# A two-layer local-attention kernel on eight cores: merged first load, a weight load issued by ACT's queue, reordered loads, 62 dummy products, a new static order

## The chip, the cores and the metric

The kernel runs on all 8 cores of one Trainium2 chip (two dies of four cores). Each core computes two of the sixteen sequences; nothing is exchanged between cores. The metric is the device time in microseconds (us) of the slowest core. Before the change the median of 3 runs is 120.89 us (120.79 to 120.97).

## The reference

```python
xn = _layernorm(x, axis=-1)                      # x: (16, 256, 128) float32
s = _L0_attn_ref(xn, w_dec_attn, w_out, b_out)   # one causal attention over 256 tokens ("dec")
g = _silu(_L0_ffn_ref(xn, wqkv, ...))            # two layers, below
x = x + s * g

def _layer(x, wqkv, qs, ksc, wo, lg, lb, w1, b1, w2, b2):
    h = shift_token(x)                           # second half of the features moved by one token
    q, k, v = split(h @ wqkv)                    # 8 heads of 64
    q = l2norm(q) * qs ; k = l2norm(k) * ksc
    q, k = rotary_xpos(q, k)
    o = local_attention(q, k, v)                 # windows of 64, looking one window back
    x = x + o @ wo
    h = layernorm(shift_token(x)) * lg + lb
    a, g = split(h @ w1 + b1)
    return x + (a * gelu(g)) @ w2 + b2
```

## The kernel before

A core holds its two sequences of 256 tokens as four tiles of 128 tokens (128 partitions by 128 features). With two layers there are eight passes, numbered n = 0 to 7 (n = 4 to 7 are the second layer); `u` is the tile. Every engine runs its own instruction list, and semaphores hold the lists together. What stands where in a list is decided by one table of numbers, `ORDER`: each step of each pass has a rank, and `in_order` sorts an engine's steps by rank. An engine takes its instructions strictly in that order, so a step that waits holds up all behind it.

The loads are all issued by SP's queue, in the order written in the code: the first two tiles of x, the identity matrix, then for layer 0 the weights of k and of q (`load_wqkv(0)`, `load_wqkv(1)`), the rotation tables (`rotate`), the weights of v (`load_wqkv(2)`), the tensors of the "dec" attention, the other two tiles of x, and the rest.

The opening of a core, with the lines of before:

- `in_stats`, `in_norm` (DVE, L758 and L753) with `inverse_std` (POOL, L444 and L446): layer norm of a tile of x.
- `x_transpose` (PE, L984): the tile is transposed against the identity; `token_shift` (ACT, L559 to L563) copies it out with the shift as `hT_hi`, and `hT_rest` (DVE, L779) makes the remainder `hT_lo`.
- `round_weights` (ACT, L547) rounds a 128x512 weight block into `wqkv_hi`; the remainder `wqkv_lo` is made by DVE for k and q (`split_first`, L769) and by POOL for v (`split_weights`, L454). Pass 0 of `k_project` or `q_project` is three products: L997, L1000, L1002.
- `k_square`, `q_square` (ACT) feed the norms; `k_inverse`, `q_inverse` (POOL, four small instructions each, L461 to L467) invert them; `q_sum`, `q_norm`, `k_sum`, `k_norm` (POOL, L482 to L501, 128x512 each) finish q and k with the rotation.
- `keep_busy` (PE, L964) is a product of zeros, 128x256 in bf16, that nothing reads: 50 of them stand between the first products.

The first layer's norms and rotations of all four tiles run through POOL; later the attention, the output product and the two-matrix feed-forward part follow on PE, ACT and DVE.

Of the kernel before, what the change touches and what calls it, by code (L numbers as in the profile page):

```python
# [8 lines left out]
ALU = mybir.AluOpType  # L9
ACT = mybir.ActivationFunctionType  # L10
AXX = mybir.AxisListType.X

CORES = 8
# [37 lines left out]
        "keep_busy": [1, 2, 3, 4, 5, 6, 7, 8, 9, 11, 12, 13, 15, 16, 17, 18, 20, 23, 26, 27, 28, 29, 30, 32, 34, 35,  # L51
        40, 41, 42, 44, 46, 47, 55, 56, 57, 59, 60, 62, 72, 73, 74, 81, 83, 98, 99, 111, 112, 113, 115, 135],
        "x_transpose": [22, 39, 92, 110, 280, 330, 403, 455],
        "k_project": [50, 101, 140, 198, 286, 337, 414, 463],
        "q_project": [48, 76, 121, 156, 290, 342, 417, 466],
        "dec_tokens": [66, 152],
        "dec_query": [64, 131],
        "v_project": [84, 106, 164, 253, 302, 372, 430, 501],
        "dec_scores": [93, 177],
        "dec_transpose": [116, 194],  # L60
        "q_transpose": [118, 160, 210, 260, 346, 393, 472, 511],
        "dec_context": [125, 207],
        "k_transpose": [136, 173, 221, 283, 361, 410, 481, 519],
        "scores": [146, 182, 230, 312, 380, 441, 490, 536],
        "p_transpose_even": [161, 201, 249, 349, 400, 476, 508, 549],
        "p_transpose_odd": [168, 217, 255, 351, 407, 478, 513, 553],
        "apply_values": [188, 240, 296, 369, 421, 493, 524, 561],
        "output": [213, 266, 333, 398, 456, 516, 545, 578],
        "shift": [223, 275, 341, 404, 468, 541, 559, 584],
        "norm_transpose": [239, 294, 356, 420, 507, 558, 585, 599],  # L70
        "up": [246, 251, 264, 300, 305, 309, 363, 366, 376, 424, 426, 437, 522, 526, 531, 562, 567, 576, 590, 592,
        602, 604, 607, 610],
        "down": [271, 317, 389, 445, 539, 587, 613, 617],
        "keep_busy_late": [566, 621, 622, 624],
        "round_weights": [31, 38, 54, 228, 232, 265],
        "token_shift": [25, 43, 97, 114, 282, 332, 408, 458],
        "k_square": [61, 109, 147, 216, 292, 344, 419, 474],
        "dxw_copy": [75, 165],
        "q_square": [52, 90, 137, 191, 297, 348, 434, 469],
        "dq_copy": [68, 148],  # L80
        "dec_masks": [70],
        "v_copy": [94, 133, 183, 279, 306, 377, 450, 532],
        "win_masks": [122],
        "dec_exps": [104, 187],
        "dpT_copy": [120, 200],
        "q_copy": [124, 167, 214, 276, 350, 405, 477, 515],
        "k_copy": [141, 178, 225, 287, 365, 416, 485, 523],
        "exps_even": [155, 193, 243, 335, 395, 461, 500, 543],
        "exps_odd": [159, 203, 247, 339, 399, 465, 506, 548],
        "p_copy_even": [169, 219, 269, 354, 411, 480, 518, 552],  # L90
        "p_copy_odd": [174, 222, 272, 357, 415, 482, 521, 557],
        "tanh": [293, 577],
        "o_copy": [208, 262, 328, 391, 438, 512, 537, 575],
        "norm_copy": [241, 298, 360, 422, 517, 560, 588, 601],
        "gelu": [257, 259, 268, 303, 310, 314, 370, 373, 382, 429, 432, 442, 525, 530, 535, 568, 571, 580, 596, 603,
        606, 609, 612, 615],
        "silu_tanh": [564, 593, 619, 626],
        "in_stats": [10, 21, 71, 77],
# [12 lines left out]
        "dec_add": [150, 212],
        "max_even": [151, 189, 238, 326, 388, 452, 495, 540],
        "max_odd": [154, 192, 242, 331, 392, 459, 499, 542],
        "x_add": [218, 273, 338, 402, 464, 520, 550, 583],
        "ffn_stats": [226, 281, 343, 409, 471, 547, 569, 586],
        "ffn_norm": [235, 289, 353, 418, 504, 555, 579, 597],
        "hidden": [261, 263, 270, 304, 313, 316, 374, 383, 384, 431, 436, 443, 528, 533, 538, 572, 581, 582, 598,
        605, 608, 611, 614, 616],
        "ffn_add": [278, 324, 396, 451, 544, 591, 618, 623],
        "half_answer": [546, 594, 620, 627],  # L120
        "gated_sum": [574, 600, 625, 628],
        "inverse_std": [14, 24, 78, 87, 231, 284, 347, 413, 479, 551, 573, 589],
        "split_weights": [63, 254, 267, 291],
        "k_sum": [117, 158, 195, 258, 301, 371, 427, 509],
        "k_inverse": [102, 149, 204, 248, 329, 397, 453, 502],
        "q_inverse": [95, 142, 185, 236, 334, 379, 460, 492],
        "q_sum": [67, 134, 170, 215, 307, 368, 444, 484],
        "q_norm": [107, 153, 190, 244, 340, 385, 467, 496],
        "k_norm": [126, 163, 209, 277, 352, 401, 473, 514],
        "add_b2": [274, 288, 345, 406, 470, 554, 556, 595],  # L130
        "inverse_sums": [197, 250, 311, 378, 425, 503, 527, 563],
        "norm_values": [199, 252, 315, 381, 428, 505, 529, 565],
        "o_transpose": [205, 256, 320, 386, 435, 510, 534, 570],
        "split_first": [37, 45],
        "k_ln": [89, 144, 180, 234, 322, 390, 447, 497],
        "k_invert": [96, 145, 186, 237, 325, 394, 449, 498],
        "q_ln": [82, 130, 179, 227, 323, 362, 454, 488],
        "q_invert": [86, 132, 181, 233, 327, 364, 457, 489],
# [16 lines left out]
def program(nc, x, identity, rotate, decode, late, wqkv, wo, w1, b1, w2, out):  # L155
# [1179 lines left out]
```

## Time and profile before

| | |
|---|---|
| Median of 3 runs | 120.89 us |
| Profiled execution, its own time | 121.16 us |
| Span of its slowest core (core 2) | 119.4 us |
| Spans of the eight cores | 117.3 to 119.4 us |
| Busy on core 2: PE, ACT, DVE, POOL | 107.1, 93.7, 83.1, 66.6 us |

The span runs from the first to the last instruction of a core; the profiled execution's own time has 1.76 us more than its longest span, and lies 0.27 us above the median. Times inside a trace count from the span's start. A digit of the 40 slices is the busy share of some 3 us in tenths.

### The profile page before, as it was taken

The numbers are of one execution on the slowest core, as the hardware profiler recorded it, in microseconds if no ns is written. First come the engines' busy times: TensorE is split into PE (matmuls) and PEld (weight loads), VectorE is DVE, ScalarE is ACT, GpSimd is POOL, SyncE is SP. The second block draws the span as 40 slices with busy tenths as digits, with TensorE's granted clock in tenths as the row PEclk, the third lists the DMA queues.
The fourth block names the chain that finished last, engine by engine and source line by source line (L and its number), as shares of the span: only waits on it lengthen the run. The fifth ranks groups of instructions, "written<-read, shape, count | busy, mean of one in ns | idle before, by whom it ended". The sixth has DMA issues, their size and how long they took to land.

```text
span 119.4 us, 3322 instructions; the slowest of 8 cores (117.3 to 119.4 us)
## 1 busy us (share of the span) xinstructions
PE 107.1 (90%) x1132; PEld 88.3 (74%) x1134; DVE 83.1 (70%) x229; ACT 93.7 (79%) x251; POOL 66.6 (56%) x136
## 2 busy tenths in 40 slices
PE   6669999999997899899899999989879899998990
PEld 4447768778797798688678797977678778787770
DVE  1366999999697764599758944996894057274782
ACT  4074779969999799769999899999949989982550
POOL 0220889989685899773785864447988100520300
PEclk9985999999999999999999999999999999999999
DMA  2699995130000000300000120000000004000001
GB/s 64 124 310 340 297 266 170 61 70 3 5 0 3 5 0 0 77 18 0 0 0 11 35 54 0 5 0 0 0 5 0 0 5 89 3 5 25 6 16 44
DMA packets 3744, 6.33 MB, mean 53 GB/s; under 512 B 542, under 2 KB 1694, under 8 KB 3728
## 3 DMA queue, kind: packets, MB, share of 16 engines
q1 hardware_dynamic: 3728, 6.12, 18.0%
q8 instruction: 9, 0.15, 0.5%
q14 instruction: 7, 0.06, 0.1%
HBM read 4.79 MB, written 0.26 MB: 42 GB/s over the span
## 4 chain that ended last, share of the span: by engine, by line
PE 54%; DVE 14%; ACT 11%; issue 8%; POOL 7%; DMA 3%; DVEq 1%; ACTq 0%; POOLq 0%
PE psum L1185 7%; PE psum L1116 6%; PE psum L1133 4%; PE psum L1095 4%; PE psum L997 3%; POOL rstd L446 3%; PE psum L1002 3%; PE psum L1124 3%; PE psum L1005 3%; DMA x_in<-in_x 3%; PE psum L1194 2%; ACT L525 2%; PE psum L1081 2%; PE psum L1048 2%; ACT pT L646 2%
## 5 line engine op out<-in xcount | busy, mean ns | idle before, releaser
L637 ACT ACTIVATE prob<-psum,nmax 128x128 f32<-128x128 f32 x64 | 17.5, 384 | 1.7 <-DVE nmax L835 1.4
L444 POOL TENSOR_SCALAR var_eps<-mean_var 128x1 f32<-128x1 f32 x12 | 2.8, 234 | 22.8 <-DVE mean_var L750 22.7
L1185 PE MATMUL psum<-hnT,w_sb 128*114 128x128 f32 (+1 forms) x96 | 14.4, 284 | 0.5 <-DVE hidT L885 0.3
L525 ACT ACT_TABLE_LOAD x10 | 12.8, 1283 | 0.9 <-PEq L1328 0.7
L1185 PEld LDWEIGHTS psum<-hnT,w_sb 128*114 128x114 f32 (+1 forms) x96 | 11.7, 177 | 2.4 <-issue 1.5
L482 POOL TENSOR_TENSOR qa<-qa,qb 128x512 f32<-128x512 f32 x8 | 10.2, 1274 | 3.6 <-DVE qb L819 3.6
L495 POOL TENSOR_TENSOR ka<-ka,kb 128x512 f32<-128x512 f32 x8 | 10.3, 1284 | 3.3 <-DVE kb L828 3.3
L997 PE MATMUL psum<-wqkv_hi,hT_hi 128*128 128x512 f32 x24 | 11.7, 489 | 0.3 <-ACT hT_hi L560 0.3
L835 DVE TENSOR_REDUCE nmax<-psum 128x4 f32<-128x512 f32 x16 | 10.3, 685 | 1.8 <-PE psum L1086 1.7
L885 DVE SCALAR_TENSOR_TENSOR hidT<-psum,b_sb,gl 114x128 f32<-114x128 f32 (+1 forms) x24 | 8.1, 348 | 4.2 <-ACT gl L674 3.9
L964 PE MATMUL psum<-warm 128*128 128x256 bf16 x50 | 9.3, 338 | 1.2 <-DVE warm L729 1.2
L674 ACT ACTIVATE gl<-psum,b_sb 114x128 f32<-114x128 f32 (+1 forms) x24 | 8.6, 366 | 2.2 <-PE psum L1185 1.2
L1002 PE MATMUL psum<-wqkv_lo,hT_hi 128*128 128x512 f32 x24 | 9.7, 404 | 0.0
L1095 PE MATMUL psum<-ident,prob 128*128 128x128 f32 x64 | 9.5, 277 | 0.1
L1117 PE MATMUL psum<-v_sb,pT 128*64 128x65 f32 x128 | 9.2, 225 | 0.0
L1133 PE MATMUL psum<-wo_sb,oT 128*128 128x128 f32 x64 | 8.8, 281 | 0.3 <-ACT oT L653 0.3
L646 ACT ACTIVATE pT<-psum 128x512 f32<-128x512 f32 x16 | 9.0, 617 | 0.2
L488 POOL TENSOR_TENSOR qa<-qa,q_rnorm 128x512 f32<-128x512 f32 x8 | 8.3, 1043 | 0.9
L501 POOL TENSOR_TENSOR ka<-ka,k_rnorm 128x512 f32<-128x512 f32 x8 | 8.3, 1042 | 0.5
L1005 PE MATMUL psum<-wqkv_hi,hT_lo 128*128 128x512 f32 x21 | 8.5, 404 | 0.0
L964 PEld LDWEIGHTS psum<-warm 128*128 128x128 bf16 x50 | 5.9, 123 | 3.5 <-DVE warm L729 1.2
L1133 PEld LDWEIGHTS psum<-wo_sb,oT 128*128 128x128 f32 x64 | 7.8, 192 | 0.8 <-ACT oT L653 0.5
(132 smaller groups left out, 314.6 us busy)
## 6 DMA issues: line engine op xcount, KB each, us to landing
wqkv_sb<-in_wqkv SPq DMA_DIRECT2D x6, 256.0 KB, 10.0
v_mid<-v_sb SPq DMA_DIRECT2D x8, 130.0 KB, 2.3
w_sb<-in_w SPq DMA_DIRECT2D x1, 682.0 KB
wo_sb<-in_wo SPq DMA_DIRECT2D x1, 512.0 KB, 10.9
late_sb<-in_late SPq DMA_DIRECT2D x1, 450.5 KB, 10.0
decode_sb<-in_decode SPq DMA_DIRECT2D x1, 448.0 KB, 7.3
rotate_sb<-in_rotate SPq DMA_DIRECT2D x1, 384.0 KB, 6.3
w_sb<-in_w SPq DMA_DIRECT2D x1, 342.0 KB
```

Of the source, the lines that this page charges most:

```text
L495: pool.tensor_tensor(ka[:, n % 2], ka[:, n % 2], kb[:, n % 2], ALU.add).then_inc(k_summed, 1)
L525: act.preload_act_table_set(name)
L637: ins = act.activation(prob[:, n % 2, e, j * P:(j + 1) * P], S[e][:, j * P:(j + 1) * P], ACT.Exp, bias=nmax[:, n % 2, e, j:j + 1])
L646: act.activation(pT[:, n % 2, e, :], S[e], ACT.Copy).then_inc(pT_copied, 1)
L835: dve.tensor_reduce(nmax[:, n % 2, e, :], S[e].rearrange("p (j k) -> p j k", j=4), AXX, ALU.max, negate=True).then_inc(nmax_ready, 1)
L964: pe.matmul(S_EVEN[:, 0:2 * P], warm[:, 0:P], warm[:, 0:2 * P], start=True, stop=True)
L997: pe.matmul(bank, hi, wqkv_hi[:, l, i], start=True, stop=False)
L1002: last = pe.matmul(bank, hi, wqkv_lo[:, l, i], start=False, stop=n == 0)
L1005: last = pe.matmul(bank, lo, wqkv_hi[:, l, i], start=False, stop=True)
L1095: ins = pe.transpose(S[e][:, c * P:(c + 1) * P], prob[:, n % 2, e, c * P:(c + 1) * P], ident[:])
L1133: ins = pe.matmul(O[:, 0:D], oT[:, n % 2, c, :], wo_sb[:, l, c, :], start=c == 0, stop=c == NCH - 1)
L1185: ins = pe.matmul(bank[0:H, cols], w1_sb[:, l, f], hnT[:, n % 2], start=True, stop=True)
```

## The change

The identity becomes a fifth "tile" of the array x, behind the first two tiles, so that one load of 192 KB brings both; the array is laid out by partition in memory (rows of 1536 bytes, where before each row was 512 bytes). Everything that read `ident` or waited for `identity_loaded` now reads that part of `x_in` and waits for `x_loaded[0]`. The weights of k are no longer loaded by SP but by ACT's queue, as ACT's first instruction, ahead of its table load. On SP the rotation tables move ahead of the weights of q. The table `ORDER` is replaced as a whole.

```diff
-            sp.dma_start(x_in[:, 0:TPS, :], xt[:, 0:TPS, :]).then_inc(x_loaded[0], 16)
-            sp.dma_start(ident[:], identity).then_inc(identity_loaded, 16)
-            load_wqkv(0)
+            sp.dma_start(x_in[:, 0:TPS + 1, :], x[:, 0:TPS + 1, :]).then_inc(x_loaded[0], 16)
+            sp.dma_start(rotate_sb[:], rotate).then_inc(rotate_loaded, 16)
             load_wqkv(1)
-            sp.dma_start(rotate_sb[:], rotate).then_inc(rotate_loaded, 16)
             load_wqkv(2)
             sp.dma_start(decode_sb[:], decode).then_inc(decode_loaded, 16)
-            sp.dma_start(x_in[:, TPS:NT, :], xt[:, TPS:NT, :]).then_inc(x_loaded[1], 16)
+            sp.dma_start(x_in[:, TPS + 1:, :], x[:, TPS + 1:, :]).then_inc(x_loaded[1], 16)
...
+            act.dma_start(wqkv_sb[:, 0, 1], wqkv[0][:, INNER:2 * INNER]).then_inc(wqkv_loaded[0], 16)
             with_tables(EXP_SET)
...
-        "round_weights": [31, 38, 54, 228, 232, 265],
+        "round_weights": [33, 46, 57, 242, 246, 247],
...
-        "k_square": [61, 109, 147, 216, 292, 344, 419, 474],
+        "k_square": [51, 126, 159, 211, 303, 373, 429, 479],
```

The new table shows best in the instruction lists. ACT, from its first instruction on, before (`hT_hi` and `xnT` are the copies of a transposed tile, `wqkv_hi` the rounded weights in the order k, q, v, `q_sq` and `k_sq` the squares of pass 0):

```order
L525 ACT_TABLE_LOAD
L559 ACTIVATE hT_hi<-psum 64x128
L560 ACTIVATE hT_hi<-psum 64x128
L563 ACTIVATE xnT<-psum 128x128
L547 ACTIVATE wqkv_hi<-wqkv_sb 128x512 x2
L559 ACTIVATE hT_hi<-psum 64x128
L560 ACTIVATE hT_hi<-psum 64x128
L563 ACTIVATE xnT<-psum 128x128
L576 ACTIVATE q_sq<-psum 128x512
L547 ACTIVATE wqkv_hi<-wqkv_sb 128x512
L570 ACTIVATE k_sq<-psum 128x512
```

ACT, the same place of the changed kernel:

```order
L526 DMA wqkv_sb<-in_wqkv 128x512
L523 ACT_TABLE_LOAD
L558 ACTIVATE hT_hi<-psum 64x128
L559 ACTIVATE hT_hi<-psum 64x128
L562 ACTIVATE xnT<-psum 128x128
L546 ACTIVATE wqkv_hi<-wqkv_sb 128x512 x2
L569 ACTIVATE k_sq<-psum 128x512
L546 ACTIVATE wqkv_hi<-wqkv_sb 128x512
L575 ACTIVATE q_sq<-psum 128x512
L581 ACTIVATE k_log<-k_ssq_c 128x8
L589 ACTIVATE k_guess<-k_log 128x8
```

The rounding of v's weights (the third `wqkv_hi`) stood behind the second tile's copies and the square of q; now it stands behind the square of k, and the second tile's copies come after the whole piece shown.

PE, from its first product on, before (`warm` are the dummy products, `ident,xn` the transposes of the first and second tile, the three lines with `wqkv` one projection, q's first and then k's):

```order
L964 MATMUL psum<-warm 128x256 x17
L984 MATMUL psum<-ident,xn 128x128
L964 MATMUL psum<-warm 128x256 x9
L984 MATMUL psum<-ident,xn 128x128
L964 MATMUL psum<-warm 128x256 x6
L997 MATMUL psum<-wqkv_hi,hT_hi 128x512
L1000 MATMUL psum<-wqkv_hi,hT_lo 128x512
L1002 MATMUL psum<-wqkv_lo,hT_hi 128x512
L997 MATMUL psum<-wqkv_hi,hT_hi 128x512
```

PE, the same place of the changed kernel (the identity is now a part of `x_in`; the first projection is k's, the second q's):

```order
L963 MATMUL psum<-warm 128x256 x17
L983 MATMUL psum<-x_in,xn 128x128
L963 MATMUL psum<-warm 128x256 x15
L996 MATMUL psum<-wqkv_hi,hT_hi 128x512
L999 MATMUL psum<-wqkv_hi,hT_lo 128x512
L1001 MATMUL psum<-wqkv_lo,hT_hi 128x512
L963 MATMUL psum<-warm 128x256 x6
L996 MATMUL psum<-wqkv_hi,hT_hi 128x512
L999 MATMUL psum<-wqkv_hi,hT_lo 128x512
L1001 MATMUL psum<-wqkv_lo,hT_hi 128x512
L983 MATMUL psum<-x_in,xn 128x128
L963 MATMUL psum<-warm 128x256 x11
```

The transpose of the second tile moved from ahead of both projections to behind them, and 15 dummies instead of 9 and 6 stand ahead of the first projection.

POOL, from the split of v's weights (`wqkv_lo`) on, before (`qa<-qa,qb` is the sum that ends q's rotation of pass 0, `var_eps` and `rstd` belong to the third and fourth tile, the lines with `newton` are one inversion):

```order
L454 TENSOR_TENSOR wqkv_lo<-wqkv_sb,wqkv_hi 128x512
L482 TENSOR_TENSOR qa<-qa,qb 128x512
L444 TENSOR_SCALAR var_eps<-mean_var 128x1
L446 TENSOR_TENSOR rstd<-var_eps,minus_half 128x1
L444 TENSOR_SCALAR var_eps<-mean_var 128x1
L446 TENSOR_TENSOR rstd<-var_eps,minus_half 128x1
L461 TENSOR_TENSOR newton<-q_ssq_c,q_guess 128x8
```

POOL, the same place of the changed kernel:

```order
L452 TENSOR_TENSOR wqkv_lo<-wqkv_sb,wqkv_hi 128x512
L459 TENSOR_TENSOR newton<-k_ssq_c,k_guess 128x8
L461 TENSOR_TENSOR newton<-newton,k_guess 128x8
L463 TENSOR_SCALAR newton<-newton 128x8
L465 TENSOR_TENSOR k_rnorm<-newton,k_guess 128x8
L480 TENSOR_TENSOR qa<-qa,qb 128x512
L459 TENSOR_TENSOR newton<-q_ssq_c,q_guess 128x8
L461 TENSOR_TENSOR newton<-newton,q_guess 128x8
```

The inversion for k came after q's, and after the two tiles' norms; now it stands directly behind the split, and q's inversion ahead of the two norms. Up to the second pass's first sum POOL has the same instructions in both lists. Later in the program neighbours change places on every engine; the counts of real instructions, and of table loads on ACT (ten), stay the same.

## Rows read from the trace of the kernel before

**Rows 1.** The page's 40 slices of core 2: TensorE's granted clock in tenths.

```profile
PEclk9985999999999999999999999999999999999999
```

**Rows 2.** The view of cores: span and mean granted clock.

```profile
core 0: 117.3 us, clock 1.000
...
core 2: 119.4 us, clock 0.986
...
core 6: 118.7 us, clock 1.000
```

**Rows 3.** Timeline of POOL, core 2: start, length, line, operation, wait before in brackets.

```profile
12.43 1.28 POOL L454 TENSOR_TENSOR wqkv_lo<-wqkv_sb,wqkv_hi 128x512 fp32r<-128x512 f32 x1 [5.26 <-ACT wqkv_hi L547]
13.66 1.29 POOL L482 TENSOR_TENSOR qa<-qa,qb 128x512 f32<-128x512 f32 x1
...
17.62 0.20 POOL L461 TENSOR_TENSOR newton<-k_ssq_c,k_guess 128x8 f32<-128x8 f32 x1
...
18.63 1.04 POOL L488 TENSOR_TENSOR qa<-qa,q_rnorm 128x512 f32<-128x512 f32 x1
...
30.55 0.20 POOL L461 TENSOR_TENSOR newton<-q_ssq_c,q_guess 128x8 f32<-128x8 f32 x1 [0.64 <-ACT q_guess L604]
```

**Rows 4.** Timelines of POOL on cores 0 and 6: the split of v's weights.

```profile
10.18 1.27 POOL L454 TENSOR_TENSOR wqkv_lo<-wqkv_sb,wqkv_hi 128x512 fp32r<-128x512 f32 x1 [4.00 <-ACT wqkv_hi L547]
11.56 1.27 POOL L454 TENSOR_TENSOR wqkv_lo<-wqkv_sb,wqkv_hi 128x512 fp32r<-128x512 f32 x1 [4.83 <-ACT wqkv_hi L547]
```

**Rows 5.** Timeline of all engines, core 2, from the start to 11.3 us.

```profile
0.72 1.28 ACT L525 ACT_TABLE_LOAD   x1 [0.72 <-PEq L1328]
...
3.75 0.29 DVE L758 BATCH_NORM_STATS2 stats<-x_in 128x6 f32<-128x128 f32 x1 [2.28 <-DMA x_in<-in_x]
...
5.80 0.33 PE L984 MATMUL psum<-ident,xn 128*128 128x128 f32 x1 [0.94 <-DVE xn L753]
...
8.12 0.63 ACT L547 ACTIVATE wqkv_hi<-wqkv_sb 128x512 fp32r<-128x512 f32 x1 [0.58 <-DMA wqkv_sb<-in_wqkv]
...
9.57 0.78 PE L997 MATMUL psum<-wqkv_hi,hT_hi 128*128 128x512 f32 x1
...
11.24 0.60 ACT L576 ACTIVATE q_sq<-psum 128x512 f32<-128x512 f32 x1 [1.70 <-PE psum L1002]
```

**Rows 6.** Timeline of SP's queue, core 2: identity, k and q, rotation tables, v.

```profile
1.21 0.45 SPq L406 DMA_DIRECT2D ident<-in_identity  x1
1.72 0.90 SPq L403 DMA_DIRECT2D wqkv_sb<-in_wqkv  x2
2.66 0.43 SPq L409 DMA_DIRECT2D rotate_sb<-in_rotate  x1
3.13 0.43 SPq L403 DMA_DIRECT2D wqkv_sb<-in_wqkv  x1
```

**Rows 7.** DMA view: KB and us to landing; identity, k, rotate, v (core 2); rotate (core 6).

```profile
ident<-in_identity SPq DMA_DIRECT2D x1, 64.0 KB, 3.5
wqkv_sb<-in_wqkv SPq DMA_DIRECT2D x1, 256.0 KB, 4.6
rotate_sb<-in_rotate SPq DMA_DIRECT2D x1, 384.0 KB, 6.3
wqkv_sb<-in_wqkv SPq DMA_DIRECT2D x1, 256.0 KB, 6.4
rotate_sb<-in_rotate SPq DMA_DIRECT2D x1, 384.0 KB, 6.7
```

**Rows 8.** Timeline of PE: the nine dummies behind the first transpose, core 2, then core 4.

```profile
5.96 1.15 PE L964 MATMUL psum<-warm 128*128 128x256 bf16 x9
5.95 2.13 PE L964 MATMUL psum<-warm 128*128 128x256 bf16 x9
```

**Rows 9.** Stretches of core 2: length, busy us of PE, PEld, DVE, ACT, POOL, clock, DMA.

```profile
11.20:15.95 4.75, 4.75 (x26) 3.28 (x25) 3.81 (x12) 3.47 (x11) 3.44 (x5) 0.98 0.96 291
```

More of the change, by code:

```diff
@@ new lines @@
+        "k_project": [44, 109, 143, 206, 299, 363, 425, 475],
+        "q_project": [56, 93, 136, 168, 305, 348, 432, 481],
+        "dec_tokens": [82, 164],
+        "dec_query": [86, 161],
+        "v_project": [78, 104, 176, 265, 340, 384, 447, 497],
+        "dec_scores": [100, 188],
+        "dec_transpose": [116, 210],
+        "q_transpose": [124, 172, 220, 294, 357, 412, 486, 525],
+        "dec_context": [127, 224],
+        "k_transpose": [140, 185, 232, 302, 371, 427, 495, 531],
+        "scores": [153, 194, 244, 320, 394, 462, 504, 541],
@@ new lines @@
+        "win_masks": [142],
+        "dec_exps": [111, 202],
+        "dpT_copy": [121, 215],
+        "q_copy": [128, 178, 226, 297, 362, 420, 490, 528],
+        "k_copy": [144, 190, 237, 308, 376, 431, 499, 535],
+        "exps_even": [167, 205, 258, 346, 406, 474, 518, 557],
+        "exps_odd": [171, 228, 263, 351, 410, 483, 523, 561],
+        "p_copy_even": [184, 233, 275, 365, 424, 494, 532, 566],
+        "p_copy_odd": [186, 240, 286, 369, 426, 496, 534, 570],
+        "tanh": [300, 609],
@@ new lines @@
+        "o_copy": [222, 272, 338, 403, 465, 530, 549, 587],
+        "norm_copy": [255, 306, 372, 434, 516, 575, 594, 614],
+        "gelu": [271, 278, 280, 311, 317, 321, 383, 387, 395, 446, 450, 457, 540, 542, 551, 582, 589, 592, 600, 615,
+        617, 621, 624, 627],
+        "silu_tanh": [584, 607, 631, 638],
+        "in_stats": [10, 13, 89, 98],
+        "in_norm": [21, 25, 110, 129],
+        "hT_rest": [35, 85, 125, 145, 298, 347, 422, 473],
+        "tables": [45, 47, 189, 192],
+        "k_rope": [102, 133, 170, 223, 307, 377, 437, 484],
@@ new lines @@
+        "x_add": [234, 287, 350, 413, 476, 537, 559, 597],
+        "ffn_stats": [241, 293, 356, 419, 482, 563, 568, 602],
+        "ffn_norm": [249, 301, 366, 428, 502, 572, 576, 610],
+        "hidden": [273, 281, 284, 316, 325, 326, 388, 393, 397, 449, 456, 458, 545, 550, 553, 585, 593, 595, 606,
+        618, 619, 623, 626, 628],
+        "ffn_add": [290, 335, 408, 466, 556, 605, 630, 635],
+        "half_answer": [569, 608, 632, 639],
+        "gated_sum": [586, 612, 637, 640],
+        "inverse_std": [15, 20, 103, 106, 245, 296, 361, 423, 485, 565, 571, 604],
@@ L152, in in_order, with program @@
     return [(steps[name], item) for _, name, item in sorted(every)]
-def program(nc, x, identity, rotate, decode, late, wqkv, wo, w1, b1, w2, out):
+def program(nc, x, rotate, decode, late, wqkv, wo, w1, b1, w2, out):
     with ExitStack() as ctx:
@@ L982, in x_transpose @@
                 else:
-                    pe.wait_ge(identity_loaded, 16)
-                pe.transpose(xT_bank(n), (x_res if l else xn)[:, u, :], ident[:]).then_inc(xT_ready, 1)
+                    pe.wait_ge(x_loaded[0], 16)
+                pe.transpose(xT_bank(n), (x_res if l else xn)[:, u, :], ident).then_inc(xT_ready, 1)
             def split_done(l, i):
@@ L1315 @@
     arrays = {
-        "identity": parts["identity"],
         "rotate": np.concatenate([parts[k] for k in ROTATE], axis=1),
@@ L1326 @@
     arrays = {f"in_{k}": np.ascontiguousarray(v) for k, v in arrays.items()}
-    x = np.ascontiguousarray(g["L0_attn_hidden_states"].reshape(CORES, SEQS * SEQ, D))
+    x = g["L0_attn_hidden_states"].reshape(CORES, NT, P, D).transpose(0, 2, 1, 3)
+    ident = np.broadcast_to(parts["identity"][None, :, None, :], (CORES, P, 1, P))
+    x = np.ascontiguousarray(np.concatenate([x[:, :, :TPS], ident, x[:, :, TPS:]], axis=2), dtype=np.float32)
     nc = bacc.Bacc("TRN2", target_bir_lowering=False, num_devices=CORES)
```

163 lines of the change are left out of this document (61 added, 102 removed).

## The prediction, made before the result was known

> **What bounds the kernel now.** I read the view of cores first. The slowest core has a span of 119.4 us, the fastest shown 117.3 [rows 2]: the same program differs by 2.1 us from core to core, so something that varies between cores is handed on to the end. To find it I followed back, in the timelines, where the cores part. POOL is the place. From the split of v's weights at 12.43 us on core 2 it runs one instruction after another and first waits at 30.55, for 0.64 us [rows 3]. The same split starts at 10.18 us on core 0 and at 11.56 on core 6 [rows 4]. Take the start from the span: 117.3 - 10.18 = 107.1; 119.4 - 12.43 = 107.0; 118.7 - 11.56 = 107.1. So all that follows the split lasts 107.1 us on all three, and what the opening gains on the slowest core, the whole kernel gains. That constant is the lever of this prediction; it holds for the old order of instructions and is no promise for the new one.
>
> What the split waits for is read on core 2 [rows 5]. x is in at 3.75 us; the layer norm brings the first transpose at 5.80, 2.05 us later. ACT rounds q's weights at 8.12, after 0.58 us of waiting for their load. PE starts q's projection at 9.57, q's square begins at 11.24, and only behind it ACT rounds v's weights, for which POOL had stood idle 5.26 us [rows 3]. On this core the granted clock also fell, in the third and fourth slices [rows 1], its lower level (1.2 GHz) after a stretch in which PE had little to do.
>
> The sum is made on the profiled execution, 121.16 us, with a span of 119.4; the 1.76 us around it are kept. The median of the runs is 120.89, 0.27 lower, and I subtract the gain from it.
>
> **The loads.** Nothing is computed that was not before; the real instructions on PE, DVE, ACT and POOL are equal in number. The 192 KB of x and identity cost one issue on SP instead of two. k's weights leave ACT's queue at 0.72 us, where now the table load starts [rows 5]; SP issued them at 1.72 [rows 6]. That puts the table load behind one issue of about 0.45 us, hidden: ACT has nothing until the first transpose. q's weights are moved behind the rotation tables. Counted in bytes, q now lands when 192 + 256 + 384 + 256 = 1088 KB are in; before, the load that ended these 1088 KB was the rotation tables, at 2.66 + 6.3 = 8.96 us on core 2 and, with the same issue time, 2.66 + 6.7 = 9.36 on core 6 [rows 6, 7]. From this the earlier start takes between nothing (if the engines that carry the data were the limit all along) and 1.0 us (the full 1.72 - 0.72). I take 0.5: q lands at 8.5 on core 2, 8.9 on core 6. v follows q: before it landed at 3.13 + 6.4 = 9.53, and no byte more is ahead of it, so its rounding doesn't wait for it where two other instructions stand between.
>
> The Trainium skill ("DMA: Bandwidth & Descriptors", section on issuing engines not being separate DMA queues) speaks against the second queue: loads issued by different engines run on the same 16 DMA engines and interleave, so that only issue time is saved. By that rule the gain in q's landing would be 0.5 us or less, one issue on SP, and x would share its engines with k's weights. No row of before has two queues loading at once.
>
> **The start of POOL's work.** In ACT's new list stand, after q's landing, the rounding of q (0.63), the square of k (0.60) and the rounding of v (0.63) [rows 5], with steps between some 1.95 us. POOL's split then starts at 10.4 us on core 2 and at 10.8 on core 6. The bounds of the landing give 9.9 to 10.9 and 10.3 to 11.3.
>
> The other branch is x: transpose at 5.80, then 15 dummies. Nine took 1.15 us on core 2 and 2.13 on core 4 [rows 8], so 15 cost 1.9 us or 3.6 and end at 7.9 or 9.5. k's three products follow; the three of q took 11.24 - 9.57 = 1.67 us at the lower clock [rows 5], about half of that at the higher. So k is done at 8.7 or 11.2, and with square and rounding (1.3) the split starts at 10.0 or 12.5. With core 2's dummies q's landing decides; with core 4's the dummies do. I take core 2's for most cores, since the dummies leave no long gap behind the transpose, and 10.8 us for the slowest core: it is 1.6 earlier than 12.43.
>
> **What the new order gives back.** On POOL k's inversion, 18.63 - 17.62 = 1.0 us [rows 3], now stands behind the split, where q's rotation isn't ready yet; it fills time. Then come q's sum and q's inversion. POOL reaches that after 1.3 + 1.0 + 1.3 = 3.6 us. ACT must by then have done twelve instructions (square of q, two for k, three copies of the second tile, two masks, copies of v and of the dec product, two for q); at 3.47 / 11 = 0.32 us each [rows 9] that is 3.8 us, without its waits for PE. POOL gets a hole there: at least 0.2, at most a whole step of 1.28 us if the copy of the dec product comes late. I take 0.5, and it is lost, because POOL has no pause until some 18 us later.
>
> The 12 more dummies stand before POOL's chain is released or where PE waits for it, and cost nothing else. What the exchanged neighbours of later passes do can't be read from any row; a step misplaced once costs or saves up to 1.28 us, a table load or one of POOL's long sums [rows 3, 5]. I take 0 of -1.28 to +1.28.
>
> **Sum.** 10.8 + 107.1 + 0.5 = 118.4 us of span against 119.4: 1.0 us less, so 120.89 - 1.0 = 119.9 us.
>
> **Rivals.**
>
> *The full start.* The loads start 1.0 us earlier as a whole, POOL finds no hole. Then the slowest core starts its split at 10.3 and ends at 117.4, 2.0 less: 118.9. For it: the slowest core of before lost time at the lower clock, which a denser PE could spare every core. Against it: x, not q, then binds, at 10.0 or later if x comes at 3.75.
>
> *Dummies at core 4's pace.* If on one core the 15 products behind the first transpose run like core 4's, the split starts at 12.5 there, with the hole 120.1 of span, 0.7 more: 121.6. It decides once that core's first x is as late as 3.75; with x a microsecond earlier, as on core 0, it costs nothing against before.
>
> *x behind k's weights* (slower). k's load now runs beside the load that all else waits for. If x lands like the identity before, at 1.21 + 3.5 = 4.7 us [rows 6, 7], the split starts at 11.0 to 13.5. If it lands with k's weights, at 1.72 + 4.6 = 6.3 us [rows 6, 7], less 1.0 for the earlier issue, so 5.3, the split comes at 11.6 with core 2's dummies and at 14.1 with core 4's; midway, 12.8, gives 120.4 of span: 121.9. It becomes slower than before from a landing of some 4.9 on. Against it: x is the smaller load and its issue is no later than k's. By the Trainium skill's rule above this is what should be feared; the time is that same 121.9.
>
> *The new order doesn't hold.* The opening gains 1.0 and a later pass gives back 0.8 to 1.3: 120.7 to 121.2. For it: the remaining 107.1 us were the same on every core only because the order was.
>
> **Chances.** Forecast 0.50 (119.4 to 120.6, its own range); full start 0.18 (118.5 to 119.4); dummies at core 4's pace 0.12; x behind k 0.08; later order 0.12. A difference under 0.2%, 0.24 us, is about what a measurement of this kernel can't tell from none. Faster by more: 0.50 + 0.18 + 0.03 of the last case = 0.71; within: 0.09, from the last case; slower: 0.20, the two others. The range leaves out the edge of the full start and most of x behind k: 118.6 to 121.5.
>
> **What would show it.** x's first statistics no later than 3.75 us on any core; q's weights landing between 8 and 9; POOL's split between 10 and 11 on the slowest core; one short wait of POOL ahead of q's inversion and none after it until the end of that stretch; the span less the split's start again near 107 to 108. The prediction is wrong if x lands later than 4.5 us, if the three products of k run at the lower clock on the slowest core, or if the rest grows by more than 1 us.

## The result, and the profile after

The changed kernel takes 125.15 us (median of 6 runs, 124.14 to 125.95) against 120.88 us before on the same chip (6 runs, 120.76 to 121.39): 1.0342 times as long, 95% interval 1.0287 to 1.0396. The forecast was 119.9 us, faster. The profiled execution took 124.14 us, with 1.84 us around its longest span; it is the fastest of the six, and the median lies 1.0 us above it. In six of the experiments below one run fell into a slower state of the chip (130.4 to 134.6 us); times and ratios leave it out.

The view of cores of the changed kernel, where [rows 2] stood before, and its slices of TensorE's granted clock on core 2, where [rows 1] stood:

```profile
core 2: 122.3 us, clock 0.983
...
core 5: 119.7 us, clock 1.000
```

```profile
PEclk9995999999999999999999999999999999999998
```

Every core is longer; the fastest, core 5, is now as slow as the slowest was. The opening of core 2, timeline of the changed kernel, answers to [rows 5] and [rows 6]:

```profile
0.72 0.40 ACTq L526 DMA_DIRECT2D wqkv_sb<-in_wqkv  x1
0.73 0.38 SPq L405 DMA_DIRECT2D x_in<-in_x  x1
1.15 1.28 ACT L523 ACT_TABLE_LOAD   x1 [1.15 <-PEq L1328]
...
5.68 0.29 DVE L757 BATCH_NORM_STATS2 stats<-x_in 128x6 f32<-128x128 f32 x1 [4.21 <-DMA x_in<-in_x]
...
7.71 0.33 PE L983 MATMUL psum<-x_in,xn 128*128 128x128 f32 x1 [2.72 <-DVE xn L752]
7.88 2.27 PE L963 MATMUL psum<-warm 128*128 128x256 bf16 x15
...
9.80 0.77 PE L996 MATMUL psum<-wqkv_hi,hT_hi 128*128 128x512 f32 x1
11.23 1.44 PE L963 MATMUL psum<-warm 128*128 128x256 bf16 x6
...
13.40 0.60 ACT L575 ACTIVATE q_sq<-psum 128x512 f32<-128x512 f32 x1 [0.82 <-PE psum L1001]
```

x is there at 5.68 us where it was at 3.75. The transpose follows 2.03 us later, as before (2.05), so nothing but the landing moved it. q's square begins at 13.40 where it was 11.24. The DMA view of core 2, where [rows 7] stood (KB, us from issue to landing), has the two loads that were issued at 0.72 and 0.73 us:

```profile
wqkv_sb<-in_wqkv ACTq DMA_DIRECT2D x1, 256.0 KB, 5.1
...
x_in<-in_x SPq DMA_DIRECT2D x1, 192.0 KB, 4.9
```

Issued together, they land together. POOL's timeline on core 2, where [rows 3] stood:

```profile
12.66 1.28 POOL L452 TENSOR_TENSOR wqkv_lo<-wqkv_sb,wqkv_hi 128x512 fp32r<-128x512 f32 x1 [4.53 <-ACT wqkv_hi L546]
14.42 0.20 POOL L459 TENSOR_TENSOR newton<-k_ssq_c,k_guess 128x8 f32<-128x8 f32 x1 [0.48 <-ACT k_guess L589]
...
17.18 0.20 POOL L459 TENSOR_TENSOR newton<-q_ssq_c,q_guess 128x8 f32<-128x8 f32 x1 [0.48 <-ACT q_guess L603]
```

The split starts at 12.66 us, 0.23 later than before, yet the core ends 2.9 later. So the 107.1 us behind the split, on which the forecast stood, have become 109.6 (108.9 to 109.2 on the other cores). Where they went is read from the chain of waits of core 2 (start, length, engine, what):

```profile
13.38 0.02 issue
13.40 0.61 ACT q_sq L575
...
14.03 0.69 DVE qa L817
...
17.90 0.69 DVE ka L826
...
21.17 0.30 DVE q_ssq L801
...
22.29 1.21 DVE xn L752
23.50 0.04 issue
23.55 0.33 PE psum L983
...
25.98 0.45 PE psum L963 x4
26.43 0.34 PE psum L1068 x4
```

From q's square on it is DVE, not POOL, that decides, until the transpose of the fourth tile at 23.55; then PE, up to the first scores (L1068). POOL's split isn't in it, here or in the chains of the other seven cores up to 29 us. Ahead of q's square the chain differs: on cores 1, 2 and 4 it runs through the dummies, and x to q's square takes 7.58 to 7.72 us; on the other five it runs through ACT's copies and DVE's split of k's weights, and takes 6.67 or 6.68. The first exponent of the scores closes this stretch (before, then after, core 2):

```profile
25.74 1.40 ACT L637 ACTIVATE prob<-psum,nmax 128x128 f32<-128x128 f32 x5 [1.10 <-DVE nmax L835]
```

```profile
28.59 1.66 ACT L636 ACTIVATE prob<-psum,nmax 128x128 f32<-128x128 f32 x6
```

So core 2 falls into four links: x's landing (3.75 before, 5.68 after: +1.93), x to q's square (7.49, 7.72: +0.23), q's square to the first exponent (14.50, 15.19: +0.69), and from there to the end (93.66, 93.71: +0.05). They sum to the 2.90 us of the span. The same four starts, read on every core of every profiled execution, give this table: median of eight cores in us, and the ratio to before with its interval. The last link is 93.5 to 93.8 us on each core of all kernels but e15 (94.1 to 94.3): what the table ranks behind the first exponent neither costs nor saves more than some 0.2 us. A run's time follows the slowest core, not the median one. So a ratio also has in it how far the cores spread: x came at 4.2 to 5.7 us in the changed kernel and at 3.2 to 3.9 in e3.

| kernel | x | x to q's square | q's square to exponent | exponent to end | span | ratio |
|---|---|---|---|---|---|---|
| before | 3.06 | 6.40 | 14.75 | 93.62 | 117.95 | |
| after | 4.45 | 6.68 | 15.18 | 93.71 | 120.4 | 1.0342 (1.0287 to 1.0396) |
| e1 old loads, new order | 3.61 | 7.96 | 15.18 | 93.72 | 120.5 | 1.0135 (1.0111 to 1.0158) |
| e2 new loads, old order | 4.52 | 6.72 | 14.52 | 93.62 | 120.1 | 1.0178 (1.0138 to 1.0217) |
| e3 after, k on SP | 3.52 | 7.02 | 15.18 | 93.68 | 119.6 | 1.0125 (1.0094 to 1.0155) |
| e4 after, strided | 4.45 | 7.20 | 15.18 | 93.68 | 120.7 | 1.0317 (1.0266 to 1.0369) |
| e5 e3, x's chain early | 3.73 | 7.19 | 16.31 | 93.72 | 120.9 | 1.0221 (1.0184 to 1.0258) |
| e6 e2, k on SP | 3.43 | 7.54 | 14.72 | 93.66 | 119.25 | 1.0126 (1.0082 to 1.0171) |
| e7 before, k on ACT | 4.80 | 7.48 | 14.73 | 93.65 | 120.35 | 1.0235 (1.0183 to 1.0287) |
| e8 e3, six fewer dummies | 3.68 | 7.65 | 15.18 | 93.74 | 120.1 | 1.0147 (1.0111 to 1.0184) |
| e9 e3, norm on ACT | 3.67 | 7.58 | 14.48 | 93.72 | 119.05 | 1.0094 (1.0064 to 1.0124) |
| e10 before, merged load | 3.57 | 6.47 | 14.71 | 93.63 | 118.4 | 1.0021 (1.0000 to 1.0042) |
| e11 after, k on ACT behind x | 3.62 | 14.04 | 15.04 | 93.70 | 126.4 | 1.0692 (1.0660 to 1.0723) |
| e12 before, identity on ACT | 3.54 | 6.21 | 14.95 | 93.61 | 118.35 | 1.0038 (1.0019 to 1.0058) |
| e13 e9, scores first | 3.55 | 7.22 | 16.83 | 93.69 | 121.3 | 1.0286 (1.0265 to 1.0307) |
| e14 e13, q ahead of tables | 3.70 | 7.20 | 16.82 | 93.74 | 121.45 | 1.0281 (1.0261 to 1.0302) |
| e15 e13, maxima first | 3.38 | 7.00 | 15.51 | 94.26 | 120.5 | 1.0230 (1.0195 to 1.0265) |
| e16 e9, links 2 and 3 | 3.56 | 6.94 | 14.50 | 93.78 | 118.7 | 1.0064 (1.0043 to 1.0084) |
| e17 e16, old loads | 3.29 | 7.49 | 14.50 | 93.70 | 118.95 | 1.0052 (1.0025 to 1.0079) |

### The profile page after: what moved, and what is told of

Read it like the earlier page. It is cut to its first block, busy times and chain, and to the rows that moved or that the text cites. A ratio compares the mean times of both kernels' runs of the same rounds, so it can differ in the third digit from the quotient of the medians.

```text
span 122.3 us, 3345 instructions; the slowest of 8 cores (119.7 to 122.3 us)
## 1 busy us (share of the span) xinstructions
PE 109.5 (89%) x1144; PEld 89.0 (73%) x1146; DVE 84.9 (69%) x229; ACT 93.9 (77%) x251; POOL 66.9 (55%) x136
## 2 busy tenths in 40 slices
DMA packets 3344, 6.33 MB, mean 52 GB/s; under 512 B 526, under 2 KB 1294, under 8 KB 3328
## 4 chain that ended last, share of the span: by engine, by line
PE 55%; DVE 15%; ACT 12%; issue 9%; DMA 4%; POOL 1%; DVEq 1%; ACTq 0%; POOLq 0%
PE psum L1184 6%; PE psum L1132 5%; PE psum L1115 4%; PE psum L1094 4%; DMA x_in<-in_x 4%; PE psum L996 3%; ACT prob L636 3%; PE psum L963 3%; PE psum L1123 3%; PE psum L1193 3%; PE psum L1001 3%; PE psum L1080 3%; ACT L523 2%; PE psum L1047 2%; PE psum L1004 2%
## 5 line engine op out<-in xcount | busy, mean ns | idle before, releaser
L523 ACT ACT_TABLE_LOAD x10 | 12.8, 1283 | 1.3 <-PEq L1328 1.2
L963 PE MATMUL psum<-warm 128*128 128x256 bf16 x62 | 11.1, 337 | 1.2 <-DVE warm L728 1.2
L493 POOL TENSOR_TENSOR ka<-ka,kb 128x512 f32<-128x512 f32 x8 | 10.3, 1283 | 2.7 <-DVE kb L827 2.7
L508 POOL TENSOR_TENSOR x_res<-x_att,late_sb 128x128 f32<-128x128 f32 x8 | 3.3, 412 | 13.2 <-DVE x_att L861 13.0
L963 PEld LDWEIGHTS psum<-warm 128*128 128x128 bf16 x62 | 7.0, 120 | 4.4 <-issue 1.3
L645 ACT ACTIVATE pT<-psum 128x512 f32<-128x512 f32 x16 | 9.5, 632 | 0.3 <-PE psum L1094 0.3
L1094 PE MATMUL psum<-x_in,prob 128*128 128x128 f32 x64 | 9.4, 276 | 0.1
L1085 PE MATMUL psum<-kT,qT 64*64 64x128 f32 x128 | 8.3, 269 | 0.0
```

Of the source, the lines that this page charges most:

```text
L493: pool.tensor_tensor(ka[:, n % 2], ka[:, n % 2], kb[:, n % 2], ALU.add).then_inc(k_summed, 1)
L523: act.preload_act_table_set(name)
L963: pe.matmul(S_EVEN[:, 0:2 * P], warm[:, 0:P], warm[:, 0:2 * P], start=True, stop=True)
L1094: ins = pe.transpose(S[e][:, c * P:(c + 1) * P], prob[:, n % 2, e, c * P:(c + 1) * P], ident)
```

## The experiments

### Loads or order: e1 and e2

e1 is the kernel before with the new `ORDER`; e2 is the changed kernel with the old one.

> The loads of the kernel before (x, the identity and k's weights as three loads on SP, k and q ahead of the rotation tables) with the new order and its 62 dummy products. Theory A, the late arrival of x is the loss: the first statistics of x stand at 2.8 to 3.8 us again, the whole opening moves forward by the 1.0 to 2.0 us that x came late, and the time is 120.5 to 122. Theory B, the new order is the loss: from POOL's split to the end it takes 109.1 us as in the changed kernel, not 107.1, although x is early; the time is 122.5 to 123.5.

> The new loads (x with the identity in one load, k's weights issued by ACT, the tables ahead of q) with the old order and its 50 dummy products. Theory A: x is late by 1.0 to 2.0 us on each core and POOL's split of the third weights with it, the rest is 107.1 us; the time is 122 to 123. Theory B: x is as late, but the landing of q's weights at 8 to 9 us decides the split as it did before, so that it comes at most 0.5 us later, and the rest is 107.1 us; the time is 120.5 to 121.5.

e1 took 122.59 us, as theory B had it; e2 123.23 us, 0.2 above what theory A gave. Both halves of the change cost. e1 has x early (3.0 to 3.8 us on its cores) and loses on the second and third links. The second is read on its core 0, DVE's timeline:

```profile
9.46 0.90 DVE L744 TENSOR_TENSOR rope_l<-rotate_sb 128x128 f32<-128x128 f32 x4 [1.25 <-DMA rotate_sb<-in_rotate]
10.28 0.68 DVE L770 TENSOR_TENSOR wqkv_lo<-wqkv_sb,wqkv_hi 128x512 fp32r<-128x512 f32 x1
```

The new order makes the tables ahead of the split of q's weights; with the tables loaded behind q, as before, q waits for them. e2 keeps the third link, and its cores spread with x: x at 4.11 us gives a span of 118.6, x at 6.33 us 121.5. Not all of it is x: cores 0 and 6 have x at 4.7 us and end at 121.0 and 121.1, with a mean granted clock of 0.970.

### Which load delays x: e3, e7, e12, e11

```
e3:   sp: x_in | + load_wqkv(0) | rotate | ...        act: - dma_start(wqkv k)
e7:   before, sp: x | ident | - load_wqkv(0) | ...     act: + dma_start(wqkv k)
e12:  before, sp: x | - ident | k | ...                act: + dma_start(ident)
e11:  after,  act: + wait_ge(x_loaded[0], 16); dma_start(wqkv k)
```

> The changed kernel with k's weights issued by SP right behind x and ahead of the tables; the merged load and the new order stay. If k's load from a second queue at the same moment is what holds x up: the first statistics of x fall back from 4.2 to 5.7 us to 2.8 to 3.8 us, and the time falls by 0.5 to 1.5 us, to about 124. If the merged load itself is slow (192 KB in packets of 1536 bytes where there were 128 KB in packets of 512): x stays at 4.2 us or later, and the time stays at 125.

> The kernel before with one edit: k's weights issued by ACT instead of SP's third place. If this alone delays x: the statistics stand at 4 to 5.7 us instead of 2.8 to 3.8, the time is 122 to 123.5. If x is delayed only as one large load with the identity: x stays at 2.8 to 3.8 us, and the time stays at 120.9.

> The kernel before with one edit: the identity (64 KB) issued by ACT at 0.7 us in place of SP's second place. If a load from a second queue delays x by its own packets among those of x: 64 KB where k's weights are 256 KB, so x comes 0.2 to 0.4 us later, k and q are issued 0.45 us earlier by SP, and the two about cancel: 120.3 to 121.2 us. If any second load beside x costs a fixed delay: x at 4 us or later as with k's weights, and 122 us or more.

> The changed kernel with one wait: ACT issues k's weights only when x has landed. If packets of k's load between those of x are what holds x up: x's first statistics are back at 3.2 to 3.9 us, k lands at 6 to 7 us, about when its rounding begins, and the time falls to 122.2 to 123. If the second queue costs in another way, or x waits for the tables and q behind it: x stays at 4.2 us or later and the time is 125 or more.

With k's weights back on SP (e3) x lands at 3.2 to 3.9 us on all cores and the time falls to 122.45 us, more than the 0.5 to 1.5 us expected. With only k's weights moved to ACT (e7) the kernel before loses 2.35%: 123.89 us, a little above the range expected. Its core 2, timeline:

```profile
0.72 0.42 ACTq L527 DMA_DIRECT2D wqkv_sb<-in_wqkv  x1
0.73 0.43 SPq L405 DMA_DIRECT2D x_in<-in_x  x1
1.22 0.46 SPq L406 DMA_DIRECT2D ident<-in_identity  x1
...
5.68 0.29 DVE L758 BATCH_NORM_STATS2 stats<-x_in 128x6 f32<-128x128 f32 x1 [4.21 <-DMA x_in<-in_x]
```

x is as late as in the changed kernel, though here it is a load of its own in 128 KB. So the merged load isn't what makes x this late (by itself it brings x 0.5 us later, e10 below); the load beside it is. The single packets of the DMA engines on core 2, counted from the trace's records (when the first and the last of them began):

```
after:  x and identity, 128 packets of 1536 B: 1.80 to 5.21 us;  k's weights, 128 of 2048 B: 2.27 to 5.44 us
e3:     x and identity, 128 packets of 1536 B: 1.74 to 2.67 us;  k's weights start at 2.46 us, behind them
before: x alone,        256 packets of 512 B:  1.81 to 2.46 us;  k's weights start at 2.78 us
e7:     x alone,        256 packets of 512 B:  3.00 to 4.26 us;  k's weights, 128 of 2048 B: 1.84 to 4.20 us
```

From one queue x's packets go out in 0.7 to 0.9 us and k's follow. From two queues they mix, and x is done only about when k is; in e7 x's first packet starts 1.2 us behind k's first. That is the rule of the Trainium skill ("DMA: Bandwidth & Descriptors", section on issuing engines not being separate DMA queues) that loads of different engines share the 16 DMA engines and interleave; here the rows agree.

e12 gives the dose: 64 KB of identity on ACT bring x to 3.3 to 3.8 us, 0.5 later on the median core than before where 256 KB of k brought 1.7 (e7); the time is 121.58 us, a little slower. Both came out above what was expected (0.2 to 0.4 us, 120.3 to 121.2). e11 turns it round. ACT issues k only when x is in; core 4, timeline:

```profile
3.68 0.38 ACTq L527 DMA_DIRECT2D wqkv_sb<-in_wqkv  x1
3.68 0.29 DVE L758 BATCH_NORM_STATS2 stats<-x_in 128x6 f32<-128x128 f32 x1 [2.20 <-DMA x_in<-in_x]
...
13.67 1.15 ACT L547 ACTIVATE wqkv_hi<-wqkv_sb 128x512 fp32r<-128x512 f32 x2 [6.72 <-DMA wqkv_sb<-in_wqkv]
```

x is early again (3.1 to 3.9 us on all cores), as the packet theory said. My time for it, 122.2 to 123, was far off: it took 129.24 us, because k now landed 10.0 us after its issue. Its packets did not mix at once with those that SP had issued before it: on core 4 its first packet started at 8.85 us (7.2 to 8.6 on the others), when the tables, q and v were out, and its last at 13.07, among packets of loads that come behind them on SP. The granted clock was lower on all cores as well (means of 0.968 to 0.985).

### Merged load and tables ahead of q: e6 and e10

Both are e2 with k on SP; e10 also puts q's weights ahead of the tables again (`load_wqkv(1)` before `rotate`), so that of the whole change only the merged load is left.

> The old order with its 50 dummy products, x and the identity in one load, the tables ahead of q's weights, and k's weights issued by SP behind x: the changed loads without ACT's issue. If ACT's issue is what the loads cost: x's first statistics at 3.2 to 3.9 us, the time 120.5 to 121.2 us. If the merged load or the tables ahead of q cost something too: x at 4 us or later, or q's landing later than 9 us, and the time 121.5 to 123.

> The kernel before with one part of the change: x and the identity in one load; k's weights second and q's third on SP, the tables fourth, the old order. If the merged load costs nothing and the tables ahead of q were the loss of the run with the old order and k on SP (122.2 us): q's weights land up to 0.5 us earlier than in the kernel before, and the time is 120.3 to 121.0. If the merged load itself costs, by 0.3 to 0.5 us of later x: 121.2 to 122.

e10 took 121.14 us, within the measurement's reach of no change: the merged load brings x 0.5 us later on the median core and q earlier, and the two cancel. e6 took 122.16 us. ACT then rounds q at 8.4 to 10.3 us, after 1.1 to 3.1 us of waiting for its landing on every core; in e10 only one core waits. So the tables ahead of q cost about 1.0 us (122.16 less 121.14; 1.3 by the two ratios) when x is not late. In the changed kernel ACT waits 0.3 to 0.6 us for q on four cores and 0.2 or less on the other four, so x's delay hid most of it.

### What the new order loses: e4, e5, e9

The chain above ends its DVE part in a normalization of 1.20 us; before, the same instruction took 0.34. Timelines of core 2, the fourth tile's normalization and POOL's neighbours: the kernel before, then the changed kernel.

```profile
17.90 0.20 POOL L463 TENSOR_TENSOR newton<-newton,k_guess 128x8 f32<-128x8 f32 x1
17.95 0.34 DVE L753 TENSOR_SCALAR xn<-x_in,mean_var,rstd 128x128 f32<-128x128 f32 x1
```

```profile
21.02 1.27 POOL L493 TENSOR_TENSOR ka<-ka,kb 128x512 f32<-128x512 f32 x1
22.29 1.20 DVE L752 TENSOR_SCALAR xn<-x_in,mean_var,rstd 128x128 f32<-128x128 f32 x1
22.37 1.04 POOL L499 TENSOR_TENSOR ka<-ka,k_rnorm 128x512 f32<-128x512 f32 x1
```

The long one ends at 23.49 us, with POOL's multiplication (23.41), and it is 1.18 to 1.21 us on all eight cores. By the Trainium skill ("SBUF — State Buffer", section on its two separate sides) DVE and POOL share one port pair as an exclusive lock, and the loser blocks for the whole instruction; the rows agree with it in that DVE ends 0.08 us behind POOL, though by the recorded starts it was DVE that began first, by 0.08 us. e4 tried to get past by writing the tile with elements two apart:

```
+ if u == 3: dst, src = [a.rearrange("p (a b) -> p b a", b=2) for a in (dst, src)]
```

> The changed kernel, with DVE's normalization of the fourth tile of x (1.19 us in the changed kernel's trace on all cores, 0.34 in the kernel before) written as two interleaved halves, elements two apart, so that it may run beside POOL's multiplication in place of waiting for its end. If POOL holds DVE there: this instruction takes 0.35 to 0.5 us, the transpose behind it and the first scores come up to 0.8 us earlier, and the time is 124.3. If its length has another cause, or the first scores wait for something else: 1.1 us or more again, or shorter but with the time at 125.

It still took 1.18 to 1.20 us, and the time is that of the changed kernel: 124.75 us. So it says nothing on the price. The run e11 does, with the changed kernel's order: on its cores 2, 3, 5 and 6 the normalization starts 0.42 to 0.44 us ahead of POOL's multiplication and takes 0.43 or 0.44 us (it ends 0.08 or 0.09 us behind POOL's addition, the instruction before), and q's square to the first exponent takes 14.45 to 14.91 us; on the other four it starts 0.06 or 0.07 us ahead, takes 1.18 to 1.20, and that link takes 15.18 or 15.19. e5 moved the whole chain of the third and fourth tiles (statistics, inverse deviation, normalization, transpose, copies) to earlier ranks:

```
- "in_stats": [10, 13, 89, 98],  "in_norm": [21, 25, 110, 129],  "inverse_std": [15, 20, 103, 106, ...
+ "in_stats": [10, 13, 65.5, 88.5], "in_norm": [21, 25, 101, 104], "inverse_std": [15, 20, 84.5, 96.5, ...
  (and x_transpose, token_shift, hT_rest of those tiles)
```

> The kernel with k's weights back on SP (122.5 us) with the steps of the third and fourth tile of x moved ahead in the new order: their statistics, POOL's inverse deviations (ahead of the first Newton steps for q, where POOL waited 0.5 us), normalization, transpose and copies, as the old order had them. If the chain behind these steps is what the new order costs (DVE has no gap from 11.3 to 20.7 us and ends in a normalization of 1.19 us beside POOL's multiplication): the two normalizations take 0.34 us each, the first exponent starts 1 to 1.5 us earlier after POOL's split, and the time is 121.0 to 121.5. If the new order loses by its other moves: the first exponent gains less than 0.3 us and the time stays at 122.5.

The normalization is 0.34 us again, beside POOL's small steps, but the kernel got slower, 123.61 us where 121.0 to 121.5 was expected. Its core 7, DVE's timeline, shows a wait that took the place:

```profile
11.45 0.29 DVE L757 BATCH_NORM_STATS2 stats<-x_in 128x6 f32<-128x128 f32 x1 [1.15 <-DMA x_in<-in_x]
...
12.03 0.69 DVE L817 TENSOR_TENSOR qa<-psum,rope_l 128x512 f32<-128x512 f32 x1
```

The third tile's load isn't in at that rank, and q's rotation queues behind it. e9 leaves the order alone and takes the instruction off DVE:

```
  pool (inverse_std, i == 3): + offset = -mean * rstd    (two [P,1] operations)
+ act, rank 118: activation(xn[:, 3], x_in[tile 3], Identity, bias=offset, scale=rstd)
- dve, rank 129: in_norm(3)
```

> The kernel with k's weights back on SP (122.5 us) with the normalization of the fourth tile of x moved from DVE to ACT, which has room there; POOL makes its offset with two more small operations (0.6 us). Nothing else in the order moves. If the 1.19 us beside POOL's multiplication lie on the path: DVE's rotation of the second tile's k ends 1.1 us earlier, the first scores come 0.5 to 1.1 us earlier after POOL's split, and the time is 121.3 to 121.9. If POOL's chain decides the first scores (it gets 0.6 us longer): the time is 122.5 to 123.

122.06 us (expected 121.3 to 121.9), and the third link is 14.46 to 14.49 us on every core where it was 15.18: 0.70 us, although POOL's steps there got 0.4 us longer (1.25 us on core 3 where e3 has 0.84). So this one instruction, with its block behind POOL, is the new order's whole loss in that link, and without it the link is shorter than before's 14.75. The time shows less of it: 0.4 us, with intervals that overlap, as the second link of e9's profiled execution is 0.57 us longer on the median core than e3's.

### Dummies and PE's queue: e8, e13, e14, e15

```
e8:   e3, keep_busy: six of the fifteen between x_transpose(0) and k_project(0) out
e13:  e9, q_project(2) 136 -> 153.5, q_square(2) 147 -> 159.5, keep_busy 148, 149, 151, 152 out  (scores(0) is 153)
e14:  e13 with q's weights ahead of the tables, tables 45, 47 -> 53.3, 53.6
e15:  e13, q_rope(2) 155 -> 166.5
```

> The kernel with k's weights back on SP (122.5 us) with nine dummy products in place of fifteen between the first transpose and the first projection. If dummy products at the lower clock set the slowest core (on core 3 there the first projection came 5.4 us after x, on core 5 3.8 us): the cores whose clock rises late gain up to 1.3 us, and the time falls to 121.5 to 122. If the clock then rises later, or DVE's split of k's weights decides: the time stays at 122.5.

> The kernel with k's weights on SP and the fourth tile's normalization on ACT (122.1 us), with PE's first scores moved ahead of the third tile's projection of q and of four dummy products, which are left out; ACT's square of that q goes behind the scores as well. If what is left of the new order's loss is PE's queue in front of the first scores (q's projection 0.7 us, four dummies 0.45 us): the scores come 1.0 us earlier after POOL's split, the rest falls from 108.4 to about 107.4, the time to 121.0. If the first exponent waits for DVE or ACT behind them, or the work moved is missed later: 121.7 to 122.5.

> The same with q's weights ahead of the tables on SP again, and DVE's tables behind its split of q's weights. With the old order the tables ahead of q cost 1.0 us (122.2 against 121.1 us). If that holds for the new order too: 120.0 to 120.6 us, faster than the kernel before. If the new order hides q's landing behind k's projection and the dummies: the same time as the run without it.

> The run with PE's first scores moved ahead (124.5 us), with DVE's rotation of the third tile's q behind the first maxima, where it stood ahead of them and held them from 23.1 to 26.2 us. If that wait alone turned the gain into a loss: the first exponent comes 14.2 to 14.7 us after POOL's split (17.0 there, 14.7 with the projection ahead of the scores) and the time is 121.7 to 122.3. If the third tile's q is missed later all the same: the first exponent as early, but the time at 123 or more.

e8 gave 122.45 us, the same. Nine dummies took 2.12 to 2.13 us on four cores there, at the lower level, where in e3 fifteen took 1.80 on six of eight. So the products left out saved nothing, with a clock that rose later. e13 (124.48 us, expected 121.0) and e14 (124.44 us, expected 120.0 to 120.6) are failed attempts, for one reason; e13, core 3, DVE's timeline:

```profile
25.02 0.69 DVE L832 TENSOR_TENSOR qa<-psum,rope_l 128x512 f32<-128x512 f32 x1 [2.51 <-ACT q_sq L590]
25.63 0.68 DVE L833 TENSOR_TENSOR qb<-psum,rope_l 128x512 f32<-128x512 f32 x1
26.22 1.28 DVE L849 TENSOR_REDUCE nmax<-psum 128x4 f32<-128x512 f32 x2
```

The scores were done by 23.5 us; DVE stood in front of their maxima waiting for the q that I had moved behind them. e15 moved that too and is better than e13 but not than e9 (123.63 us, expected 121.7 to 122.3): its maxima start at 23.22 on core 3, but ACT's square of the same q, which waits for PE until 24.11, and two copies are ranked ahead of the exponent and hold it until 25.34. PE, relieved of 0.70 us of projection and 0.45 of dummies, waited 0.68 us for POOL instead (e13, core 3), and its first scores came 12.06 us behind q's square where e9 has 12.25. So PE's queue holds the scores by no more than 0.2 us; that theory of mine fell.

### Do the links add up: e16 and e17

e16 is e9 with q ahead of the tables, DVE's `tables` behind its split of q, and without the six dummies between k's and q's first projections; e17 is the same with the loads of before.

> From the first exponent to the end every kernel so far takes 93.5 to 93.8 us, so the time is made of three links: x's landing, x to the square of q, square of q to the first exponent. This kernel keeps the new order with the fourth tile's normalization on ACT (last link 14.5 us, 14.75 before) and works on the second link: the merged load, then k, q and the tables on SP, DVE's tables behind its split of q's weights, and without the six dummy products between k's and q's first projections. If the links add up: x at 3.5 us, q's square 6.0 to 6.6 us later, the median core's span 117.7 to 118.3 us, where the kernel before has 118.0, and the time 120.3 to 121.0. If the clock falls without the six dummies, or DVE's split of k's weights holds q's square anyway: 121.3 to 122.

> The same with the loads of the kernel before (x alone first, the identity second, then k, q and the tables on SP). x comes 0.3 to 0.5 us earlier than in the merged load (3.0 to 3.2 us on the median core), q's weights 0.3 us later. If x's landing is the first link: the median core's span 117.4 to 118.0 and the time 120.0 to 120.8, the fastest of all. If q's landing binds instead: as with the merged load.

The links add to the span (e16: 3.56 + 6.94 + 14.50 + 93.78 = 118.8, measured 118.7), but the second did not shrink as hoped, and the times are 121.62 and 121.58 us, about 0.5% above before (120.3 to 121.0 and 120.0 to 120.8 were expected). One reason, in e17, core 1, ACT's timeline:

```profile
10.32 0.63 ACT L557 ACTIVATE wqkv_hi<-wqkv_sb 128x512 fp32r<-128x512 f32 x1 [1.48 <-DMA wqkv_sb<-in_wqkv]
10.86 0.58 ACT L592 ACTIVATE q_sq<-psum 128x512 f32<-128x512 f32 x1
```

The new order rounds v's weights ahead of q's square (before: behind it), and with q early ACT waits there for v, on six of e17's cores (0.54 to 1.48 us) and four of e16's (0.18 to 0.84). No run of the new order puts v's rounding back behind q's square, so what this wait costs is not shown. No kernel of this study is faster than the one before.

## Why the prediction was wrong

The span was forecast at 118.4 us and measured at 122.3. Of the 3.9 us, 1.9 are the term for the split's start (10.8 against 12.66), where x failed, and 2.0 the terms behind it (107.1 and 0.5 against 109.6), where the new order's milestone failed.

- **x no later than 3.75 us: failed.** It came at 4.2 to 5.7 us. I held against this rival that x is the smaller load and issued no later; issued together, the packets mix, and the smaller load waits for most of the larger. e7 alone shows 2.35%, e3 takes 2.7 us back (125.15 to 122.45; 2.6 by the ratios). The rival was named, with its rule, and given 0.08. The landing from which it costs was put at some 4.9 us; midway between its two cases, with POOL's hole, its own sum gives 4.3.
- **q's landing between 8 and 9 us: held** about. On cores whose ACT waits for it the rounding starts at 8.3 to 9.1 us (four cores). But it no longer decided: it is in no core's chain of waits.
- **The split on the slowest core at 10.8 us: failed,** 12.66, by x and by k's products at the lower clock (first product 0.77 us on core 2, the granted clock at half in the fourth slice).
- **107.1 us behind the split as a constant: failed, and it teaches most.** It was true (106.8 to 107.5 on the eight cores; up to 108.1 in e7, where the mean granted clock of cores 1, 2 and 7 was 0.97) of an order in which q's square stands 1.2 us ahead of the split (11.24 and 12.43 on core 2). The new order does k first and puts the split 0.74 us ahead of q's square (12.66 and 13.40). The 1.93 us between these two positions, and 0.69 us of the third link, make up the 2.6 by which split to first exponent grew. In the new order the split is in no core's chain of waits. Counted from q's square, the stretch to the end is 108.2 us before and 108.9 after.
- **POOL's hole of 0.5 us: right in size** (0.48 before q's steps, and on core 2 a second of 0.48 before k's), though 0.5 was a pick between 0.2 and 1.28, and without consequence, as POOL was not the chain.
- **The 12 more dummies cost nothing: failed in part.** On three cores (1, 2 and 4) the chain runs through the fifteen, which took 2.27 to 3.19 us there and 1.80 on the others; but leaving six out gained nothing (e8).
- **Later passes 0, of -1.28 to +1.28: right,** 0.05 us on core 2, though no row had been read for it. The one misplaced step of the order sits before the first exponent: 0.70 us (e9).

The rival "x behind k's weights" gave 121.9 us. The profiled execution has 124.14: its split was as that rival had it (12.66 us against 12.8; in part luck, as x came at 5.68 us and not at 5.3, and the fifteen dummies took 2.27 us, nearer its shorter case), and the 1.9 us of span that are missing (122.3 against 120.4) lie behind the split, where the new order had moved q's square; that I had made a rival of its own and not added.

## What to carry to other kernels

A load that everything waits for should have the DMA engines to itself; here another load issued from a free queue at the same moment delayed it by 0.5 us for 64 KB (e12) and 1.7 us for 256 KB (e7), and issued 3 us later that load came behind what the other queue had issued before it (e11). A constant "from here to the end" belongs to an order of instructions: before using it on a new order, check which of the milestones now comes last, and count from that one. When a step of DVE is moved, look at what DVE and POOL are doing at the new place.

## What the runs showed that was not expected

- One fp32 normalization of 128x128 on DVE took 0.34 us beside POOL's small steps and 1.18 to 1.21 us when POOL's 128x512 multiplication started 0.06 to 0.08 us after it, strided or not; with 0.42 us between the two starts (e11) it took 0.43.
- The same 256 KB landed 5.1 us after issue when issued first of all (core 2 of the changed kernel) and 10.0 us after when issued at 3.68 us (core 4 of e11).
- The granted clock was at the higher level from 3.9 to 6.2 us on in seven of e3's cores; in e8, with six dummies fewer behind the first transpose, four of eight had it only from 9.4 to 10.6 us on. Whether the six are the reason was not tried again.
